# Graph attention on one core: order of casts, one store, mask terms, low parts of h and the last masks

**Profile.** The page is one execution under the profiler, slowest core; times in us unless marked ns, Lnnn a source line. Parts: engine busy times, 40 slices in busy tenths (PEclk is TensorE's granted clock), DMA queues, the critical chain, the costliest instruction groups (busy, mean ns, idle before and its releaser), DMA issues.

```text
span 498.5 us, 17211 instructions
## 1 busy us (share of the span) xinstructions
PE 488.1 (98%) x5112; PEld 413.7 (83%) x5112; DVE 430.4 (86%) x2242; ACT 455.2 (91%) x1841; POOL 182.4 (37%) x273
## 2 busy tenths in 40 slices
PE   8999999999999999999999999999999999999996
PEld 7787888888888888888888888888888888888875
DVE  6589998989898898898888889889889888766797
ACT  3789999999999999999989999999999999998996
POOL 5631134334334424433433443433442433321143
PEclk9999999999999999999999999999999999999999
DMA  7656787768878768787776878767786765554432
GB/s 237 201 162 197 226 244 252 217 213 257 265 226 257 246 210 253 237 256 240 236 242 206 272 231 254 248 217 236 239 267 207 243 223 180 152 173 163 151 108 95
DMA packets 114844, 108.90 MB, mean 218 GB/s; under 512 B 12784, under 2 KB 99696, under 8 KB 114800
## 3 DMA queue, kind: packets, MB, share of 16 engines
q1 hardware_dynamic: 114800, 108.45, 69.3%
HBM read 57.28 MB, written 51.12 MB: 217 GB/s over the span
## 4 chain that ended last, share of the span: by engine, by line
PE 92%; DVE 3%; issue 2%; POOL 1%; ACT 1%; DVEq 0%; ACTq 0%; POOLq 0%
PE G_ps L1085 41%; PE S_ps L1157 20%; PE S_ps L1102 10%; PE PT_ps L1140 10%; PE PT_ps L1124 9%; DVE h_lo L847 1%; DVE probsT L935 1%; POOL w_lo L590 1%; DVE probs L901 0%; ACT h_hi L740 0%; PE G_ps L1140 0%; PE G_ps L1172 0%; POOL rstd L582 0%; PE PT_ps L1146 0%; PE S_ps L1166 0%
## 5 line engine op out<-in xcount | busy, mean ns | idle before, releaser
L668 ACT ACTIVATE probs<-probs,negmax 128x128 f32<-128x128 f32 x528 | 204.7, 397 | 0.9 <-DVE negmax L901 0.9
L901 DVE CUSTOM_DVE_ANT_0 probs<-S_ps,bias 128x128 f32<-128x128 f32 x768 | 167.0, 286 | 41.2 <-PE S_ps L1102 40.2
L1085 PE MATMUL G_ps<-h_hi,w_hi 128*128 128x512 f32 x288 | 120.6, 420 | 1.2 <-POOL w_lo L590 0.8
L1085 PE MATMUL G_ps<-h_hi,w_lo 128*128 128x512 f32 x288 | 116.2, 405 | 0.0
L1085 PE MATMUL G_ps<-h_lo,w_hi 128*128 128x512 f32 x288 | 113.1, 394 | 0.0
L689 ACT ACTIVATE probs_blocks<-probs,negmax 128x128 f32<-128x128 f32 x240 | 93.5, 391 | 16.5 <-DVE negmax L901 15.9
L668 ACT ACTIVATION_READ_ACCUMULATOR probs<-probs,negmax 128x1 f32 x528 | 103.5, 196 | 0.0
L575 POOL TENSOR_TENSOR var_eps<-meanvar,eps_col 128x1 f32<-128x1 f32 x64 | 18.9, 295 | 220.0 <-DVE meanvar L824 219.9
L602 POOL TENSOR_TENSOR w_raw<-w_raw,rinv 128x384 f32<-128x384 f32 x60 | 56.4, 939 | 60.1 <-issue 55.8
L623 POOL TENSOR_TENSOR w_raw<-w_raw,x_ring 128x384 f32<-128x384 f32 x63 | 64.6, 1025 | 19.0 <-DVE w_raw L922 10.4
L1085 PEld LDWEIGHTS G_ps<-h_hi,w_hi 128*128 128x128 f32 x288 | 54.1, 188 | 14.9 <-POOL w_lo L590 1.2
(11 more groups left out here) (73 smaller groups left out, 743.4 us busy)
## 6 DMA issues: line engine op xcount, KB each, us to landing
probs_rows<-probs_blocks SPq DMA_DIRECT2D x60, 256.0 KB, 2.2
probs_moved<-probs_rows SPq DMA_DIRECT2D x240, 64.0 KB, 2.5
out_dram<-w_raw SPq DMA_DIRECT2D x63, 192.0 KB, 2.2
x_ring<-in_x_dram SPq DMA_DIRECT2D x62, 192.0 KB, 2.8
w_raw<-out_rows SPq DMA_DIRECT2D x120, 96.0 KB, 2.5
xhat_rows<-xhat_blocks SPq DMA_DIRECT2D x28, 384.0 KB, 3.5
xhat_moved<-xhat_rows SPq DMA_DIRECT2D x112, 96.0 KB, 2.5
out_rows<-xhat SPq DMA_DIRECT2D x15, 384.0 KB, 2.3
```

Of the source, the lines that this page charges most:

```text
L668: last = nc.scalar.activation(p, p, ACT.Exp, bias=negmax[:, e, j * KC + m:j * KC + m + 1], scale=TURN, accum_out=rowsum[:, e, m * HC + j:m ...
L901: return nc.vector.tensor_tensor_reduce(probs[:, a, j, m, :], S_ps[:, j, m * N:(m + 1) * N], bias[(z.par + 1) % 2][:, z.s, :], 1.0, LARGES ...
L1085: mm = nc.tensor.matmul(G_ps[:, u % 2, :], pairs[n][0], pairs[n][1], start=(n == 0), stop=(n == len(pairs) - 1))
```

**Timings so far.**

- time, median of 3 runs: 500.38 us (500.05 to 500.71)
- profiled execution, own time: 500.26 us
- profiled execution, span: 498.5 us
- TensorE matmul (PE): busy 488.1 us, 98%
- ScalarE (ACT): busy 455.2 us, 91%
- VectorE (DVE): busy 430.4 us, 86%
- GpSimd (POOL): busy 182.4 us, 37%
- chain of waits that ended last: PE 92%, DVE 3%, issue 2%, POOL 1%, ACT 1%
- granted TensorE clock, mean: 1.0

**Computes.**

```python
# x: (64, 128, 384), adj: (64, 128, 128), 12 heads of 32 columns
h = jnp.maximum(_layernorm(x, axis=-1), 0.0)
q = _split_heads(h @ Wq + bq); k = _split_heads(h @ Wk + bk); v = _split_heads(h @ Wv + bv)
scores = jnp.einsum('bhqd,bhkd->bhqk', q, k) / jnp.sqrt(HD)
adj_e = adj[:, None, :, :]
scores = scores + beta * adj_e
scores = jnp.where(adj_e > 0, scores, -9e15)
probs = jax.nn.softmax(scores, axis=-1)
out = jnp.einsum('bhqk,bhkd->bhqd', probs, v)
x = x + out.transpose(0, 2, 1, 3).reshape(B, N, D)
```

**Change tried.** Five places differ. The casts of the weights go in the order 0 to 8 instead of 6 ahead of 5, and VectorE's low part of slice 6 moves behind the low part of h in its slot. In the first group ScalarE stores unit 2 in slot 1, between the LayerNorms of graphs 5 and 6, instead of in slot 2. The mask terms and biases of graphs 0 and 1 are made in slot 1 ahead of the low part of h (taken from the transposed xhat), that of graph 2 in slot 2. In the second group the low parts of its first two graphs go from the end of slot 1 to behind the mask of slot 2. In the last group all four slots, not only its first, mask the four heads of the first block ahead of the other eight, and ScalarE's first four exponentials wait for those four alone.

```diff
--- before.py
+++ after.py
@@ -56,7 +56,7 @@
 
 WARM = [8, 2, 2, 3, 3]
 
-SPLIT_ORDER = [0, 1, 2, 3, 4, 6, 5, 7, 8]
+SPLIT_ORDER = [0, 1, 2, 3, 4, 5, 6, 7, 8]
 
 
 def gnn_attention(nc, x, adj, wq, bq, wk, bk, wv, bv, beta, out):
@@ -282,7 +282,7 @@
                         self.norms = []
                         self.act_norms = ([4], [5], [], [])[s], ([], [6], [7], [])[s], ([], [], [], [8, 9])[s]
                         self.stats = ([5, 6], [7], [8, 9], [10, 11])[s]
-                        self.masks = ([], [0], [1], [2])[s]
+                        self.masks = ([], [0, 1], [2], [])[s]
                     elif n == 1 and s == 0:
                         self.norms, self.stats, self.masks = [], [12, 13], [3]
                         self.act_norms = [10, 11], [], []
@@ -292,6 +292,12 @@
                     if n == 1 and s < 2:
                         self.parts = ([], [0, 1])[s]
                     self.norms, self.stats = [q for q in self.norms if q < B], [q for q in self.stats if q < B]
+
+                self.first_p = self.static and n == 0
+
+                self.lows, self.lows_behind = self.parts, []
+                if self.static and n == 1 and s in (1, 2):
+                    self.lows, self.lows_behind = ([], [2])[s - 1], ([], [0, 1])[s - 1]
 
                 self.first_a = self.A and not self.E
                 self.early_v = self.static and n == 1 and s < 2
@@ -379,7 +385,7 @@
 
         def fours_first(z):
 
-            return z.first_a or z.first_f
+            return z.first_a or z.F
 
         def started(count):
             return not isinstance(count, int) or count > 0
@@ -652,12 +658,12 @@
             def exponentials(z, m, ahead=0):
 
                 e = (z.s - 1 + ahead) % 2
-                if z.static and z.e in (0, B - GROUP) and m == 1:
+                if z.static and (z.e == 0 or z.e >= B - GROUP) and m == 1:
 
                     act.wait_ge(masked, z.e + 1)
                 if m == 0:
-                    if z.static and z.e == B - GROUP:
-                        act.wait_ge(masked_four, 2)
+                    if z.static and z.e >= B - GROUP:
+                        act.wait_ge(masked_four, z.e - (B - GROUP) + 2)
                     else:
                         act.wait_ge(masked, z.e + 1)
 
@@ -757,7 +763,8 @@
                         exponentials(z, 1)
                 if z.P:
                     for u in STORE_0[z.s]:
-                        store_qk(z, u)
+                        if not z.first_p:
+                            store_qk(z, u)
                 if z.E:
                     exponentials(z, 2)
                     if z.F and not z.A:
@@ -767,6 +774,8 @@
                 if z.P:
                     for u in STORE_1[z.s]:
                         store_qk(z, u)
+                    if z.first_p and z.s == 1:
+                        store_qk(z, 2)
                 for q in z.act_norms[1]:
                     normalise(z, q)
                 if z.Q:
@@ -985,6 +994,8 @@
                     reciprocals(z)
                 if z.A:
                     mask(z)
+                for p in z.lows_behind:
+                    low_part(z, p)
                 for d in z.pv:
                     store_outT(z, d)
                 if z.early_v and not z.first_a:
@@ -1006,9 +1017,6 @@
                 if z.T and not z.P and z.s > 0:
                     low_part(z, z.s)
                 first = z.static and z.groups(0) == 0
-                if first and z.s == 2:
-
-                    weights_low(2 * KC)
                 values_here = z.A and z.P and not z.closing and not z.early_v
                 for n, q in enumerate(z.stats):
                     s, at = z.place(q)
@@ -1024,25 +1032,34 @@
                         if values_here:
                             add_bv(z)
                     statistics(q, s)
+                if first and z.s == 1:
+
+                    for p in z.masks:
+                        mask_terms(p)
+                        mask_bias(p)
                 if first:
                     low_part(z, z.s)
+                if first and z.s == 2:
+
+                    weights_low(2 * KC)
+                masks = z.masks if not (first and z.s == 1) else []
                 if z.P:
                     if first or not z.stats:
-                        for p in z.masks[:1]:
+                        for p in masks[:1]:
                             mask_terms(p)
                         if values_here:
                             add_bv(z)
-                    for p in z.masks[:1]:
+                    for p in masks[:1]:
                         mask_bias(p)
                 if z.R and not (z.P and z.pv):
                     transpose_probs(z)
-                for p in z.masks[1:]:
+                for p in masks[1:]:
                     mask_terms(p)
                     mask_bias(p)
                 if z.A and z.closing:
                     add_bv(z)
                 if z.T and z.P and not first:
-                    for p in z.parts:
+                    for p in z.lows:
                         low_part(z, p)
                 if z.R and z.P and z.pv:
```

**After the run.** The kernel needs nearly the same time, 0.24% less.

| | before | changed |
|---|---|---|
| time, median | 500.38 us (500.05 to 500.71) | 499.11 us (498.90 to 499.79) |
| ratio, 95% interval | | 0.9976 (0.9968 to 0.9985) |
| profiled execution, span | 498.5 us | 497.1 us |
| PE, ACT, DVE, POOL busy | 488.1, 455.2, 430.4, 182.4 us | 487.4, 455.3, 430.8, 182.0 us |

What follows compares the result with a forecast made beforehand. The prediction took TensorE to set the pace nearly throughout. It wrote 500.38 - 1.2 - 0.5 + 0.4 = 498.28 us, gave back 0.8 us and forecast 499.1 us, between 498.3 and 500.2.

Steps and rivals of the forecast that it cites:

- First group: First loop section: casting slice 5 ahead of 6 removes TensorE's 0.79 us idle, unit 2 is stored earlier; 1.2 us won.
- Early masks: First loop section: masks built early use idle VectorE time and win nothing by themselves.
- Second group: Second section: low parts of h behind the mask remove a wait of about 0.8 us; 0.5 us of it kept.
- Last group: Last group: values matmuls wait for six masks instead of three; three slots lose about 0.15 us each, 0.4 us.
- The sum: Whole kernel: 500.38 - 1.2 - 0.5 + 0.4, written as 498.28 us by all terms.
- unfounded discount: Whole kernel: 0.8 us given back for shifts that ScalarE or VectorE, both about 90% busy, do not follow.
- The rival with the gain of 1.7 us taken back: Second section: TensorE waits for VectorE, losing the 1.7 us; last group costs 0.4: about 500.8 us; no separate chance given.

**Why the time came out where it was forecast, and which step was wrong.**

The prediction was 499.1 us, and 499.11 us were measured (500.38 before, ratio 0.9976, interval 0.9968 to 0.9985). The terms were nearly right. The sum that was written down was not.

The main cause is the order of the casts. In the kernel before, ScalarE cast weight slice 6 ahead of slice 5, though the projection of the first group needs 5 first; GpSimd's low part of slice 5 waited 2.18 us for the cast, and TensorE 0.79 us for that. The casts in the order 0 to 8 alone, on the kernel before (with VectorE's low part of slice 6 moved behind the low part of h in its slot), gave 499.22 us (0.9974 of before, 0.9963 to 0.9985). In that kernel TensorE needed 10.33 us from the first projections to the first scores instead of 11.40. The changed kernel with slices 5 and 6 swapped back took 500.58 us.

Step by step:

- First group: 1.2 us was forecast for the casts and the earlier store together. From the first projections to the first scores TensorE needed 10.08 us instead of 11.40, so 1.32 us. Of it the casts alone gave 1.07. With the store put back 0.14 to 0.22 us were lost, by a single trace and not much above the differences of up to 0.1 us between kernels that are alike there.
- Early masks: forecast to win nothing. With them put back to where they were the kernel took 499.01 us, no more than with them (499.11). Right.
- Second group: the values matmuls no longer wait 0.8 us for a mask with two low parts of h ahead of it; 0.5 us of that was to be kept, the rest to be lost to a later add of bv. With the low parts put back the kernel took 499.51 us, 0.40 more, and the changed kernel's trace has the new wait for v, 0.52 us. The mechanism was right, the size 0.1 us too large.
- Last group: 0.4 us was to be lost, because the values matmuls wait for six masks instead of three. They start 1.41 us after the first mask of their slot instead of 1.14. From the last group's first scores to its last probabilities-times-v the stretch grew from 22.97 to 23.47 us, so 0.50: 0.13, 0.29 and 0.08 us in its last three slots, where 0.15 each was forecast. With the old order there the kernel took 498.64 us, the fastest of the study.
- The sum: the step that failed. 500.38 - 1.2 - 0.5 + 0.4 is 499.08 us; the prediction wrote 498.28. It then gave back 0.8 us for shifts that ScalarE or VectorE would not follow. There was no such loss: from the scores of the second group's slot 3 to the last group's first scores it took 421.30 us in both kernels and 421.30 to 421.36 in all six others, so whatever is won ahead of them arrives in full. The gain of the casts alone passed the second group in full too (21.04 us from the first scores to the scores of its slot 3, against 21.06 before). A false subtraction and an unfounded discount of the same size cancelled, and that was luck; without both the forecast would have been the same 499.1 us. The lower bound of the range, 498.3 us, is that false sum rounded.

The rival with the gain of 1.7 us taken back by VectorE in the second group did not happen: only the new wait of 0.52 us for v did, and it fell on that section's own gain.

The Trainium skill, "Perfetto Trace Analysis", section "Optimization Strategy", advises to find the gaps on the engine that is to be kept busy, and the semaphore that ends each. The traces agree: TensorE was busy 488.1 us before and 487.4 after, a difference that does not name the cause, while two gaps of 0.79 and 0.75 us and what came of them carried the gain.

**What to carry to other kernels.**

Where one engine is busy nearly without a gap, list its few gaps and undo each at the producer: here an engine two steps upstream (ScalarE's cast, then GpSimd's low part) worked two pieces in the wrong order, and one swapped pair of numbers was worth more than the rest of the change. When a consumer needs only the first part of a series, count how many instructions run until its signal; an order that serves one reader (ScalarE's exponentials) can be paid for by another (TensorE's values), and only the one on the path counts. Change one part at a time: this change would have been 0.35 to 0.5 us faster without its last part.

**What the runs showed of the hardware.**

The same instruction on VectorE took very different times, according to what GpSimd was doing. The mask term (128x128 fp32, both sides in SBUF) took 0.21 to 0.28 us in the first 60 us, but 1.02 us at 25.52 in the kernel before, where GpSimd's low part of a slice ran from 25.46 to 26.46; the mask term ended at 26.54. At 22.55 it took 0.66 us and ended at 23.21, beside a low part that ended at 23.13. The bias took 0.31 to 0.35 us, and 0.99 us at 17.87 in the changed kernel beside a low part of 17.67 to 18.71. These lines are of the timelines of VectorE and GpSimd, first of the kernel before, then of the changed kernel:

```profile
22.55 0.66 DVE L857 TENSOR_SCALAR mask_term<-adj_in 128x128 f32<-128x128 f32 x1
...
25.46 1.00 POOL L590 TENSOR_TENSOR w_lo<-w_raw,w_hi 128x384 fp32r<-128x384 f32 x1
...
25.52 1.02 DVE L857 TENSOR_SCALAR mask_term<-adj_in 128x128 f32<-128x128 f32 x1
...
26.58 0.35 DVE L866 SCALAR_TENSOR_TENSOR bias<-adj_in,beta_turned,mask_term 128x128 f32<-128x128 f32 x1
```

```profile
17.67 1.04 POOL L596 TENSOR_TENSOR w_lo<-w_raw,w_hi 128x384 fp32r<-128x384 f32 x1
...
19.87 1.02 POOL L596 TENSOR_TENSOR w_lo<-w_raw,w_hi 128x384 fp32r<-128x384 f32 x1
...
16.87 0.23 DVE L866 TENSOR_SCALAR mask_term<-adj_in 128x128 f32<-128x128 f32 x1 [0.45 <-DMA adj_in<-in_adj_dram]
...
17.23 0.35 DVE L875 SCALAR_TENSOR_TENSOR bias<-adj_in,beta_turned,mask_term 128x128 f32<-128x128 f32 x1
...
17.87 0.99 DVE L875 SCALAR_TENSOR_TENSOR bias<-adj_in,beta_turned,mask_term 128x128 f32<-128x128 f32 x1
...
20.13 0.53 DVE L829 BATCH_NORM_STATS2 bn<-x_ring 128x6 f32<-128x384 f32 x1
```

In all three the VectorE instruction ends just behind GpSimd's, as if it had waited for it. The batch norm statistics, with one input, did not suffer: 0.53 us at 20.13, inside the low part of 19.87 to 20.89 us. The Trainium skill, "SBUF — State Buffer", section "Who interferes with whom", says that VectorE and GpSimd share a pair of ports which one instruction holds to its end; that tensor_scalar can take it, and so does an instruction with two SBUF inputs while GpSimd reads SBUF, and that one with a single input outside these modes does not. These rows agree in all three points. It goes the other way too: GpSimd's shift at 25.22 in the changed kernel took 0.51 us instead of 0.26, beside a low part on VectorE (two SBUF inputs) that ran from 25.05 to 25.60. Which of two instructions starts first can thus be worth 0.8 us of VectorE's time, and a duration read from one trace is not the duration after a change.

A wait of TensorE costs more than its idle time. Ahead of the nine values matmuls of slot 2 of the second group stands a projection matmul, behind them a transpose. From the start of the one to the start of the other the kernel before needed 2.83 us, with 0.75 us of idle time between, and the changed kernel, which does not wait there, 1.85 us. The kernel with the low parts put back needed 2.84 us, with 0.77 us idle. So each wait cost 0.22 to 0.23 us on top of its gap. The two timelines of TensorE, first of the kernel before, then of the changed kernel:

```profile
41.46 0.40 PE L1085 MATMUL G_ps<-h_lo,w_hi 128*128 128x512 f32 x1
...
44.29 1.03 PE L1140 MATMUL PT_ps<-ident,probs 128*128 128x128 f32 x8
```

```profile
39.98 0.40 PE L1102 MATMUL G_ps<-h_lo,w_hi 128*128 128x512 f32 x1
...
41.83 1.03 PE L1157 MATMUL PT_ps<-ident,probs 128*128 128x128 f32 x8
```
